# A grouped convolution and an FFN on one Trainium2 core: three quarters of z by Strassen's seven products, in a new order of every engine's work, with y's block sums on GpSimd

## The chip, the cores and the metric

The kernel runs on one core of one Trainium2 chip (trn2). The metric is device time in microseconds of one execution, as the median of several runs. The profile is of one execution, whose own time stands beside its span in the table below.

## What is computed

x is 64 samples of 64 channels by 1024 positions. A grouped convolution (4 groups, 9 taps) plus a term of the condition and a bias gives y; an FFN is applied to y, and x is added to what comes out. Cut to what matters:

```
y = conv(x, weight, groups=4, padding=4) + (cond @ c_weight.T)[:, :, None] + bias[:, None]
z = y @ W.T + b                         # [64*64 rows, 1024] by [1024, 1024]
u = y @ A[e]                            # 8 experts of rank 16: 128 columns in all
m = sum over e of p[e] * (u[e] @ B[e])
gamma = min(0.5 * norm(z) / (norm(m) + 1e-6), 1)      # norms over the 1024 columns of a row
out = x + z + gamma * m
```

## The kernel before, in words

All matrix products are made in about fp32 precision from pairs: each operand is split into a high part, rounded to the type fp32r, and the rest ("hi" and "lo"), and each product is three matmuls, hi by hi, hi by lo, lo by hi (`three`, L273). ScalarE makes the high parts (copies, L425), VectorE the rests (subtractions, `rest`, L543).

The 64 samples are done in 16 steps of four (`NB`). A step has four groups of channels (g = 0 to 3) and 256 rows of y, in two tiles of 128 (w = 0, 1). For each group:

- SyncE loads the group's x (`load_group`), GpSimd makes two differences of it (`differ`, L759), ScalarE and VectorE split the 128x768 result (`x_high`, `x_low`).
- TensorE's `conv` (L280) makes three sums of 256 columns, three matmuls each: one that both halves share (`odd_ps`) and one for each half (`conv_ps`).
- VectorE adds the bias to the shared one (L552), adds that to the halves (L558), transposes (`turn_y`, L566), and with ScalarE splits y into `yT_hi` and `yT_lo` (`y_high`, `y_low`).

From y, TensorE makes per step `u` (24 matmuls of 256 columns), z in four banks' worth, one for each tile w and half h of the 1024 columns (8 chunks of K, 24 matmuls of 512 columns each, 96 a step), and `m` for each tile (6 matmuls of 512 columns). VectorE adds b to z (`z_bias`, L597), ScalarE squares and sums z and m (`square_z`, `square_m`), GpSimd adds z to x (`add_x`, L746) and takes the roots of the sums (`roots`, L752), VectorE works out gamma and finishes the tile (`finish`, L614: three tiny instructions and one of 128x1024), SyncE stores it.

The order of work on each engine is written out by hand, in a `step` function per engine that is run in a hardware loop; each engine works in order, and semaphores tie them. TensorE's step t makes u, z and m of the rows of step f = t-1 with the four convs of step t put between:

```
def step(t, par, turn):                 # TensorE, L347-363; z(f, fp, w, h, part)
    u(f, fp); z 0,0 parts 0-2; conv(t, 0); z 0,0 part 3; z 0,1 parts 0-2
    conv(t, 1); z 0,1 part 3; m(f, 0); z 1,0 parts 0-1; conv(t, 2)
    z 1,0 parts 2-3; conv(t, 3); z 1,1 parts 0-3; m(f, 1)
```

Steps 0 and 1 (the head) are written out apart, with the loading and splitting of W (`w_low`, `first_z`), and the last step f = 15 has no convs.

Of the kernel before, what the change touches and what calls it, by code (L numbers as in the profile page):

```python
# [24 lines left out]
ODD, EVEN = NB * I, NB * (I + 1)  # L25
RAW = EVEN + 3 * ODD
WARM = 46


def build(nc, x, xc, rows, toep, ffn_w, ffn_b, ffn_a, ffn_bm, out):  # L30
# [5 lines left out]
    LAST = W2 * STEPS - 1  # L36
    WCH = 4 * H

    with ExitStack() as ctx:
# [13 lines left out]

        row_add = sb("row_add", [P, G, N])
        b_rows = sb("b_rows", [P, O])
        x_in = sb("x_in", [P, 2, RAW])
        x_keep = sb("x_keep", [P, 2, W2, L])
        odd_part = sb("odd_part", [P, NB, I])
        y = sb("y", [P, 2, NB, J])
        yt = sb("yt", [P, 2, NB, J])  # L60
        zb = sb("zb", [P, W2, O])
        squares = sb("squares", [P, O // 2])
        stage = sb("stage", [P, 4, 2 * (EVEN + ODD)])

        half = sb("half", [P, 2])
        ssq = sb("ssq", [P, W2, 2])
        ssq_half = sb("ssq_half", [P, 1])
# [8 lines left out]
        OG = P // S  # L76
# [5 lines left out]
        toep_nat = zb[:, :, :].rearrange("p w o -> p (w o)")[:, 0:G * 3 * P].rearrange("p (g c m) -> p g c m", g=G, c=3)  # L82
        a_nat = stage[:, 3, 0:O]
        b_nat = stage[:, 1, 0:O]
        w_nat = [stage[:, 0, 0:O], stage[:, 1, 0:O], stage[:, 2, 0:O], x_keep[:, 1, 0, :], x_keep[:, 1, 1, :],
                 x_keep[:, 0, 0, :], x_keep[:, 0, 1, :], stage[:, 0, 0:O]]

        z_ps = ctx.enter_context(nc.psum_tensor("z_ps", [P, H, BANK], F32))
        m_ps = ctx.enter_context(nc.psum_tensor("m_ps", [P, H, BANK], F32))
        conv_ps = [ctx.enter_context(nc.psum_tensor(f"conv_ps{i}", [P, 2, NB, I], F32)) for i in range(2)]  # L90
        odd_bank = ctx.enter_context(nc.psum_tensor("odd_ps", [P, 2, NB, I], F32))
        odd_ps = odd_bank[:, 0, :, :]
        side = ctx.enter_context(nc.psum_tensor("side", [P, BANK], F32))
# [784 lines left out]
```

## Time and profile before

| | |
|---|---|
| median of 3 runs | 539.21 us (537.73 to 540.06) |
| the profiled execution's own time | 538.0 us |
| its span, first to last instruction | 535.9 us |
| mean granted clock of TensorE | 0.994 of full |
| TensorE busy | 520.8 us (97%), 2777 matmuls |
| VectorE busy | 347.6 us (65%) |
| ScalarE busy | 184.8 us (34%) |
| GpSimd busy | 209.8 us (39%) |
| DMA | 56.98 MB, 106 GB/s on average |

The busy time of an engine is what its instructions took; durations of consecutive instructions overlap a little, so the distance from one start to the next is the better price of one in a row of many. The time outside the span (538.0 - 535.9 = 2.1 us) is launch and end. "DVE" is VectorE, "ACT" ScalarE, "POOL" GpSimd, "PE" TensorE's matmuls, "PEld" its weight loads.

### The profile page before, as it was taken

Reading aid. Unit: us, or ns where it says so; the run is one execution under the profiler, and the core shown is the slowest. Engines: PE = TensorE matmul, PEld = TensorE weight load, DVE = VectorE, ACT = ScalarE, POOL = GpSimd, SP = SyncE. Lnnn points to the kernel's source line nnn. Section 1 sums busy time; section 2 is a strip of 40 time slices with the busy share of each in tenths; the row PEclk is TensorE's granted clock in tenths of the full one; section 3 lists DMA queues with packets and bytes.
Section 4 is the critical chain, followed back from the end, with each engine's and each line's share of the span. In section 5 each row is a group of like instructions: output and inputs, shape, how many; then the busy total and the mean of one; then the engine's idle time right before and its main releaser. Section 6 shows DMA issues by size and latency. Waiting matters only on the chain.

```text
span 535.9 us, 8074 instructions
## 1 busy us (share of the span) xinstructions
PE 520.8 (97%) x2777; PEld 449.2 (84%) x2777; DVE 347.6 (65%) x543; ACT 184.8 (34%) x292; POOL 209.8 (39%) x196
## 2 busy tenths in 40 slices
PE   7789999999999999999999999999999999999994
PEld 7677888888888888888888888888888888888883
DVE  5998485784747667474775748577474767748423
ACT  6463343323433323342332424332243332333211
POOL 2673444243444325344233544324344432533220
PEclk9989999999999999999999999999999999999998
DMA  8715242231414223132231413223141422331101
GB/s 282 313 41 194 82 157 80 100 119 59 157 39 154 82 83 132 59 131 65 105 130 47 169 44 133 79 98 118 59 159 38 156 80 98 118 99 63 54 21 58
DMA packets 20892, 56.98 MB, mean 106 GB/s; under 512 B 2320, under 2 KB 2960, under 8 KB 20880
## 3 DMA queue, kind: packets, MB, share of 16 engines
q1 hardware_dynamic: 20880, 56.83, 30.3%
q8 instruction: 6, 0.10, 0.1%
q14 instruction: 6, 0.05, 0.0%
HBM read 40.05 MB, written 16.78 MB: 106 GB/s over the span
## 4 chain that ended last, share of the span: by engine, by line
PE 91%; DVE 5%; issue 3%; POOL 1%; ACT 0%; DVEq 0%; POOLq 0%
PE z_ps L276 62%; PE conv_ps L276 8%; PE side L276 8%; PE m_ps L276 8%; PE odd_ps L276 4%; PE m_ps L340 1%; DVE yT_lo L543 1%; DVE wt_lo L543 1%; DVE xs_lo L543 1%; POOL x_keep L749 0%; DVE yt L566 0%; DVE y L578 0%; DVE a_lo L543 0%; DVE y L558 0%; PE side L359 0%
## 5 line engine op out<-in xcount | busy, mean ns | idle before, releaser
L276 PE MATMUL z_ps<-wt_hi,yT_hi 128*128 128x512 f32 x512 | 200.3, 391 | 3.7 <-DVE yT_lo L543 3.7
L762 POOL TENSOR_TENSOR x_in<-x_in 128x256 f32<-128x256 f32 x120 | 100.9, 863 | 259.7 <-DMA x_in<-in_xc 259.7
L276 PE MATMUL z_ps<-wt_lo,yT_hi 128*128 128x512 f32 x512 | 200.1, 391 | 0.0
L276 PE MATMUL z_ps<-wt_hi,yT_lo 128*128 128x512 f32 x512 | 199.2, 389 | 0.0
L276 PEld LDWEIGHTS z_ps<-wt_hi,yT_hi 128*128 128x128 f32 x512 | 96.4, 188 | 22.1 <-POOL wt_lo L769 2.4
L276 PEld LDWEIGHTS z_ps<-wt_hi,yT_lo 128*128 128x128 f32 x512 | 96.2, 188 | 20.6
L276 PEld LDWEIGHTS z_ps<-wt_lo,yT_hi 128*128 128x128 f32 x512 | 96.4, 188 | 17.0
L425 ACT ACTIVATE xs_hi<-x_in 128x768 fp32r<-128x768 f32 (+1 forms) x62 | 52.1, 841 | 149.5 <-PE conv_ps L276 143.5
L749 POOL TENSOR_TENSOR x_keep<-x_keep,zb 128x1024 f32<-128x1024 f32 x29 | 70.7, 2438 | 32.3 <-DVE zb L599 32.3
L425 ACT ACTIVATE yT_hi<-yt 128x512 fp32r<-128x512 f32 x64 | 40.5, 633 | 121.1 <-DVE yt L566 121.1
L543 DVE TENSOR_TENSOR xs_lo<-x_in,xs_hi 128x768 fp32r<-128x768 f32 (+1 forms) x62 | 72.4, 1168 | 5.0 <-ACT xs_hi L425 4.8
L605 DVE TENSOR_SCALAR den<-norms 128x1 f32<-128x1 f32 x32 | 4.6, 145 | 103.9 <-POOL norms L757 103.5
L543 DVE TENSOR_TENSOR yT_lo<-yt,yT_hi 128x512 fp32r<-128x512 f32 x64 | 50.1, 783 | 16.7 <-ACT yT_hi L425 10.5
L451 ACT ACTIVATE squares<-zb 128x1024 bf16<-128x1024 f32 x31 | 32.8, 1058 | 55.6 <-DVE zb L599 51.9
L599 DVE TENSOR_TENSOR zb<-z_ps,b_rows 128x512 f32<-128x512 f32 x60 | 40.2, 669 | 15.3 <-PE z_ps L276 15.3
L558 DVE TENSOR_TENSOR y<-conv_ps,odd_part 128x512 f32<-128x512 f32 x60 | 41.5, 692 | 9.5 <-PE conv_ps L276 5.4
L566 DVE STREAM_TRANSPOSE yt<-y 128x512 f32<-128x512 f32 x64 | 45.6, 712 | 2.2
L618 DVE SCALAR_TENSOR_TENSOR x_keep<-m_ps,gamma,x_keep 128x1024 f32<-128x1024 f32 x31 | 39.8, 1284 | 1.1
L552 DVE TENSOR_TENSOR odd_part<-odd_ps,row_add 128x256 f32<-128x256 f32 x60 | 25.1, 418 | 22.6 <-PE odd_ps L276 22.5
L276 PE MATMUL conv_ps<-xs_hi,toep_hi 128*128 128x256 f32 x136 | 39.0, 287 | 0.7 <-DVE toep_lo L543 0.7
L276 PE MATMUL conv_ps<-xs_lo,toep_hi 128*128 128x256 f32 x136 | 38.7, 285 | 0.0
L276 PE MATMUL conv_ps<-xs_hi,toep_lo 128*128 128x256 f32 x136 | 38.7, 285 | 0.0
(67 smaller groups left out, 628.6 us busy)
## 6 DMA issues: line engine op xcount, KB each, us to landing
x_keep<-in_x SPq DMA_DIRECT2D x32, 512.0 KB, 3.8
x_in<-in_xc SPq DMA_DIRECT2D x62, 258.0 KB, 2.7
out<-x_keep SPq DMA_DIRECT2D x31, 512.0 KB, 2.6
stage<-in_w SPq DMA_DIRECT2D x4, 512.0 KB, 6.3
x_keep<-in_w SPq DMA_DIRECT2D x4, 512.0 KB, 10.5
stage<-in_xc SPq DMA_DIRECT2D x2, 258.0 KB, 5.3
zb<-in_toep SPq DMA_DIRECT2D x4, 128.0 KB, 4.7
b_rows<-in_b SPq DMA_DIRECT2D x1, 512.0 KB, 9.4
```

Source lines behind the costliest of these rows:

```text
L276: mm = pe.matmul(ps, a, b, start=(first and i == 0 and k == 0), stop=(last and i == len(pairs) - 1 and k == 2))
L340: pe.matmul(bank[:, 0:P], warm[:, :], warm[:, :], start=True, stop=True)
L425: return act.activation(dst, src, ACT.Copy)
L451: act.activation(squares[:, :].bitcast(BF16), zb[:, w, :], ACT.Square, accum_out=ssq[:, w, 0:1]).then_inc(squared, 1)
L543: return dve.tensor_tensor(dst, whole, high.bitcast(F32), ALU.subtract)
L552: dve.tensor_tensor(odd_part[:, :, :], odd_ps, row_add[:, g, bass.ds(t * NB, NB)].unsqueeze(2).to_broadcast([P, NB, I]), ALU.add).then_inc ...
L558: dve.tensor_tensor(y[:, g % 2, :, :].rearrange("p n (s i) -> p s n i", s=2), conv_ps[g % 2][:, :, :, :], odd_part[:, :, :].unsqueeze(1).t ...
L566: dve.transpose(yt[:, g % 2, :, :].rearrange("p n j -> p (n j)"), y[:, g % 2, :, :].rearrange("p n j -> p (n j)")).then_inc(y_turned, 1)
L599: dve.tensor_tensor(half_of(zb[:, w, :], h), z_ps[:, h, :], half_of(b_rows, h), ALU.add).then_inc(z_biased, 1)
L618: dve.scalar_tensor_tensor(x_keep[:, par, w, :], m_ps[:, :, :].rearrange("p h c -> p (h c)"), gamma[:, w:w + 1], x_keep[:, par, w, :], ALU ...
L749: pool.tensor_tensor(x_keep[:, par, w, :], x_keep[:, par, w, :], zb[:, w, :], ALU.add).then_inc(x_added, 1)
L762: pool.tensor_tensor(differences(t, g, s), even_blocks(t, g)[:, :, s:s + I], odd_blocks(t, g), ALU.subtract).then_inc(differences_ready, 1)
```

## The change

For z, chunks 0 to 5 of K are taken as a 2 by 2 block product (tile w by K half of three chunks, K half by column half h), and done by the seven products of Strassen's scheme in Winograd's form instead of eight; chunks 6 and 7 stay plain. That holds for the rows of f = 2 to 15; f = 0 and f = 1 stay plain. What that brings with it:

- Blocks of W are combined once (T1, T2, T3, N4: 12 pieces of 256 KB loaded again, `sum_t` on GpSimd, `t_high`, `t_low`), during steps 0 and 1.
- Per step four block sums of y (S1 to S4), in two halves (g0 = 0, 1): GpSimd's `sums`, four instructions of 128x192 each, then `s_high` on ScalarE (128x768) and `s_low` on VectorE (128x768). The raw sums have one buffer, `s_raw`.
- z has four banks. ScalarE seeds a bank (with b, or with a product made in another bank, `pass_on`), and TensorE adds onto it. Six such 128x512 copies a step: `pass_on` three times, `seed_e`, `keep_e`, `seed_a`.
- There is one bank for the convolution. ScalarE's `seed` writes the shared sum plus the bias into it (four instructions of 128x128 with a pointer bias), TensorE's `conv_rest` adds onto it, VectorE's `turn_y` transposes straight from it. VectorE's additions at L552 and L558 are gone. `conv` is cut into `conv_odd` and `conv_rest`.
- `y_high` and `y_low` are two instructions each per group (384 and 128, or 192 and 320 columns).
- VectorE's `z_bias` is gone; it adds two of the banks to x (`add_z`) and gathers the other two from the bank and a kept part (`gather_z`), and GpSimd adds these to x (`add_zb`, 128x512). Squares of z are of 128x512 each.
- The order of the work on all engines is new, step f's products come in TensorE's step t = f+1 as before, and m(f, 1) slides into the next step. The store queue is reordered to match.

The diff, cut to the steps and what they call:

```diff
+    def product(bank, left, right):
+        return onto(z_ps[:, bank, :], [(*left(i), *right(i)) for i in range(SU)])
...
     def step(t, par, turn):
+        f, r = t - 1, t - 3
+        pe.wait_ge(y_lo_ready, 4 * f + 2)
+        pe.wait_ge(z_seeded[0], f + 1)
+        product(0, y_of(par, 0, 0), w_of(B11)).then_inc(p1_done, 1)
+        m(f - 1, 1)
+        conv_odd(t, 0)
+        pe.wait_ge(z_seeded[1], f + 1)
+        product(0, y_of(par, SU, 0), w_of(B21))
+        plain(f, par, 0, 0).then_inc(z_done[0], 1)
+        conv_rest(t, 0)
+        u(f, par)
+        pe.wait_ge(s_lo_ready, 2 * r + 2)
+        product(1, s_of(S2), t_of(T2)).then_inc(p6_done, 1)
+        pe.wait_ge(e_seeded, r + 1)
+        product(0, s_of(S1), t_of(T1)).then_inc(p5_done, 1)
+        pe.wait_ge(u_lo_ready, f + 1)
+        conv_odd(t, 1)
+        pe.wait_ge(z_seeded[2], f + 1)
+        product(2, s_of(S3), t_of(T3)).then_inc(p7_done, 1)
+        conv_rest(t, 1)
+        conv_odd(t, 2)
+        product(1, s_of(S4), w_of(B22))
+        plain(f, par, 0, 1).then_inc(z_done[1], 1)
         m(f, 0)
+        conv_rest(t, 2)
+        conv_odd(t, 3)
+        pe.wait_ge(z_seeded[3], f + 1)
+        product(2, y_of(par, SU, 1), w_of(N4))
+        plain(f, par, 1, 0).then_inc(z_done[2], 1)
+        conv_rest(t, 3)
+        plain(f, par, 1, 1).then_inc(z_done[3], 1)
+
...
+    def seed(t, g):
+        act.wait_ge(odd_done, odd_count(t, g))
+        act.wait_ge(y_turned, group_count(t, g) - 1)
+        for n in range(NB):
+            put = act.activation(conv_bank(t, g)[:, n, :, :],
+                                 odd_ps[:, n, :].unsqueeze(1).to_broadcast([P, 2, I]), ACT.Identity,
+                                 bias=row_add[:, g, bass.ds(t * NB + n, 1)])
+        put.then_inc(conv_seeded, 1)
...
+    def pass_on(src, dst, done, f):
+
+        act.wait_ge(done, f - 1)
+        act.wait_ge(z_squared[dst], f)
+        copy(z_ps[:, dst, :], z_ps[:, src, :]).then_inc(z_seeded[dst], 1)
...
+    def seed_e(f):
+        act.wait_ge(z_squared[0], f + 1)
+        act.wait_ge(b_differs, 1)
+        copy(z_ps[:, 0, :], half_of(b_rows, 1)).then_inc(e_seeded, 1)
+
+    def keep_e(f):
+        act.wait_ge(p5_done, f - 1)
+        act.wait_ge(z_squared[3], f)
+        copy(e_kept[:, :], z_ps[:, 0, :]).then_inc(e_ready, 1)
+
+    def seed_a(f):
+        act.wait_ge(e_ready, f - 2)
+        copy(z_ps[:, 0, :], half_of(b_rows, 0)).then_inc(z_seeded[0], 1)
...
     def step(t, par, turn):
         f = t - 1
...
+        pass_on(0, 1, p1_done, f)
+        if is_step(t, 3):
+            y_high(f, par, 3)
+        square_bank(f - 1, 2)
+        seed(t, 0)
+        s_high(f, 1)
+        if not is_step(t, 3):
+            square_zb(f - 1, 1)
+        square_m(f - 1, 1)
+        square_bank(f, 0)
         u_high(f)
+        seed_e(f)
         x_high(t, 2)
+        y_high(t, 1 - par, 0)
+        pass_on(1, 2, p6_done, f)
+        keep_e(f)
+        seed(t, 1)
+        pass_on(2, 3, p7_done, f)
+        seed(t, 2)
+        seed_a(f + 1)
         x_high(t, 3)
+        y_high(t, 1 - par, 1)
+        square_zb(f, 0)
         square_m(f, 0)
+        seed(t, 3)
         if more:
             x_high(t + 1, 0)
+        y_high(t, 1 - par, 2)
+        s_high(t, 0)
         if more:
             x_high(t + 1, 1)
+        y_high(t, 1 - par, 3)
+
...
+    def s_low(f, g0):
+        dve.wait_ge(s_hi_ready, 2 * f + g0 - 3)
+        place, high = (v[:, :, :, :].rearrange("p j i (n g0 o) -> p g0 (j i) n o", n=NB, g0=2)[:, g0]
+                       for v in (s_lo, s_hi))
+        rest(place, s_raw[:, :, :, :, :].rearrange("p j i n o -> p (j i) n o"), high).then_inc(s_lo_ready, 1)
...
+    def gather_z(f, w):
+        dve.wait_ge(z_done[2 * w + 1], f + 1)
+        dve.wait_ge(e_ready, f - 1)
+        other = 3 - 2 * w
+        dve.wait_ge(x_added[other], f + w)
+        dve.wait_ge(z_squared[other], f + w)
+        dve.tensor_tensor(zb[:, :], z_ps[:, 2 * w + 1, :], e_kept[:, :], ALU.add).then_inc(zb_ready, 1)
...
     def step(t, par, turn):
         f = t - 1
...
+        if not is_step(t, 3):
+            add_z(f - 1, 1 - par, 2, turn + par - 1)
+            gather_z(f - 1, 1)
+        y_low(f, par, 3)
+        x_low(t, 1)
+        s_low(f, 1)
+        add_z(f, par, 0, turn)
+        turn_y(t, 0)
         u_low(f)
+        finish(f - 1, 1 - par, 1)
         x_low(t, 2)
+        y_low(t, 1 - par, 0)
+        turn_y(t, 1)
+        gather_z(f, 0)
         x_low(t, 3)
+        y_low(t, 1 - par, 1)
+        turn_y(t, 2)
+        finish(f, par, 0)
+        y_low(t, 1 - par, 2)
+        turn_y(t, 3)
         if more:
             x_low(t + 1, 0)
+        s_low(t, 0)
+
...
+    def sums(f, g0):
+
+        done = 8 * f + 4 * g0 - 16
+        one, two = (yt[:, s, :, :].rearrange("p n (k o) -> p k n o", k=KT) for s in (g0, 2))
+        pool.wait_ge(y_turned, group_count(f, 2 + g0))
+        if not is_step(4 * (2 * f + g0), 16):
+            pool.wait_ge(s_lo_ready, 2 * f + g0 - 4)
+        pool.tensor_tensor(s_raw[:, S1], two[:, 0:SU], two[:, SU:PLAIN], ALU.add).then_inc(s_steps, 1)
+        pool.tensor_tensor(s_raw[:, S3], one[:, 0:SU], two[:, 0:SU], ALU.subtract).then_inc(s_steps, 1)
+        pool.wait_ge(s_steps, done + 1)
+        pool.tensor_tensor(s_raw[:, S2], s_raw[:, S1], one[:, 0:SU], ALU.subtract).then_inc(s_steps, 1)
+        pool.wait_ge(s_steps, done + 3)
+        pool.tensor_tensor(s_raw[:, S4], one[:, SU:PLAIN], s_raw[:, S2], ALU.subtract).then_inc(s_steps, 1)

     def w_low(k):
...
+    def roots(f, w, squares_of_m=0):
+        for h in range(H):
+            pool.wait_ge(z_squared[2 * w + h], f + 1)
+        pool.wait_ge(m_squared, W2 * f + w + 1 + squares_of_m)
+        pool.tensor_tensor(ssq[:, w, 0:2], ssq[:, w, 0:2], ssq[:, w, 2:4], ALU.add).then_inc(z_summed, 1)
+        pool.wait_ge(z_summed, W2 * f + w + 1)
+        pool.tensor_tensor(norms[:, w, :], ssq[:, w, 0:2], half[:, :], ALU.pow).then_inc(norms_ready, 1)
...
     def step(t, par, turn):
         f = t - 1
...
+        sums(f, 1)
+        if not is_step(t, 3):
+            add_zb(f - 1, 1 - par, 1, turn + par - 1)
+        differ(t, 2)
+        roots(f - 1, 1)
+        differ(t, 3)
         if more:
             differ(t + 1, 0)
+        add_zb(f, par, 0, turn)
+        sums(t, 0)
         roots(f, 0)
+        if more:
+            differ(t + 1, 1)
+
```

## Rows read from the trace of the kernel before

**Rows 1.** Busy time of each engine; the chain that ended last, by engine (the page)

```profile
PE 520.8 (97%) x2777; PEld 449.2 (84%) x2777; DVE 347.6 (65%) x543; ACT 184.8 (34%) x292; POOL 209.8 (39%) x196
PE 91%; DVE 5%; issue 3%; POOL 1%; ACT 0%; DVEq 0%; POOLq 0%
```

**Rows 2.** The copy u_hi, once a step: duration ns min/median/max, first and last start us

```profile
L425 ACT ACTIVATE u_hi<-side x15: 375/384/385, 59.3 to 504.2; 128x256 fp32r<-128x256 f32 x15
```

**Rows 3.** Waits of PE: us in total, times, longest

```profile
PE z_ps L276 <- DVE yT_lo L543: 3.7, 2, 2.0
...
PE odd_ps L276 <- DVE xs_lo L543: 0.7, 1, 0.7
```

**Rows 4.** Timeline of PE: start us, us, instruction

```profile
260.56 0.28 PE L276 MATMUL odd_ps<-xs_lo,toep_hi 128*128 128x256 f32 x1
260.67 0.28 PE L276 MATMUL odd_ps<-xs_hi,toep_lo 128*128 128x256 f32 x1
...
263.13 0.39 PE L276 MATMUL m_ps<-pb_lo,u_hi 128*128 128x512 f32 x1
263.36 0.39 PE L276 MATMUL m_ps<-pb_hi,u_lo 128*128 128x512 f32 x1
...
267.21 0.28 PE L276 MATMUL odd_ps<-xs_hi,toep_lo 128*128 128x256 f32 x1
```

**Rows 5.** Chain of waits in the head: start us, us, what

```profile
41.90 0.96 DVE xs_lo L543
54.88 1.53 PE m_ps L276 x6
56.41 2.86 PE side L276 x24
```

**Rows 6.** Groups of ACT by line and form: busy us, mean ns

```profile
L425 ACT ACTIVATE xs_hi<-x_in 128x768 fp32r<-128x768 f32 x60 | 50.9, 848 | 146.1 <-PE conv_ps L276 143.5 <-POOL x_in L762 2.6
L425 ACT ACTIVATE yT_hi<-yt 128x512 fp32r<-128x512 f32 x64 | 40.5, 633 | 121.1 <-DVE yt L566 121.1
L490 ACT ACTIVATE stage<-stage,small 128x1024 f32<-128x1024 f32 x1 | 1.1, 1136 | 0.0
L425 ACT ACT_TABLE_LOAD x1 | 1.3, 1283 | 0.7 <-PEq L868 0.7
```

**Rows 7.** Timeline of DVE: start us, us, instruction, idle before

```profile
254.40 0.15 DVE L605 TENSOR_SCALAR den<-norms 128x1 f32<-128x1 f32 x1 [6.78 <-POOL norms L757]
...
255.04 1.28 DVE L618 SCALAR_TENSOR_TENSOR x_keep<-m_ps,gamma,x_keep 128x1024 f32<-128x1024 f32 x1
...
258.65 0.71 DVE L566 STREAM_TRANSPOSE yt<-y 128x512 f32<-128x512 f32 x1
259.29 0.65 DVE L599 TENSOR_TENSOR zb<-z_ps,b_rows 128x512 f32<-128x512 f32 x1
260.06 0.69 DVE L543 TENSOR_TENSOR yT_lo<-yt,yT_hi 128x512 fp32r<-128x512 f32 x1
260.67 0.95 DVE L543 TENSOR_TENSOR xs_lo<-x_in,xs_hi 128x768 fp32r<-128x768 f32 x1
261.54 0.42 DVE L552 TENSOR_TENSOR odd_part<-odd_ps,row_add 128x256 f32<-128x256 f32 x1
...
264.90 1.45 DVE L543 TENSOR_TENSOR xs_lo<-x_in,xs_hi 128x768 fp32r<-128x768 f32 x1
267.64 0.42 DVE L552 TENSOR_TENSOR odd_part<-odd_ps,row_add 128x256 f32<-128x256 f32 x1 [1.30 <-PE odd_ps L276]
```

**Rows 8.** Timeline of POOL: start us, us, instruction, idle before

```profile
250.03 1.33 POOL L762 TENSOR_TENSOR x_in<-x_in 128x256 f32<-128x256 f32 x2 [3.83 <-DMA x_in<-in_xc]
251.32 2.39 POOL L749 TENSOR_TENSOR x_keep<-x_keep,zb 128x1024 f32<-128x1024 f32 x1
253.66 0.70 POOL L757 TENSOR_TENSOR norms<-ssq,half 128x2 f32<-128x2 f32 x1
264.45 2.43 POOL L762 TENSOR_TENSOR x_in<-x_in 128x256 f32<-128x256 f32 x2 [10.09 <-DMA x_in<-in_xc]
```

More of the change, by code:

```diff
@@ L272, in _, with three @@
         def _(pe):
-            def three(ps, pairs, first=True, last=True):
+            def three(ps, pairs, first=True, last=True, seeded=False):
                 for i, (lh, ll, rh, rl) in enumerate(pairs):
@@ L368, in _ @@
                 first_z(0, 0, part)
-            for part in range(3):
+            for part in range(2):
                 first_z(1, 0, part)
             pe.wait_ge(sum_ready, 1)
-            conv(1, 0)
+            conv_odd(1, 0)
+            first_z(1, 0, 2)
+            conv_rest(1, 0)
+            conv_odd(1, 1)
             first_z(1, 0, 3)
-            conv(1, 1)
+            conv_rest(1, 1)
+            first_z(0, 1, 0)
+            conv_odd(1, 2)
+            first_z(0, 1, 1)
+            conv_rest(1, 2)
@@ L375, in _ @@
+            conv_odd(1, 3)
+            first_z(0, 1, 2)
+            conv_rest(1, 3)
             pe.wait_ge(a_ready, 1)
             u(0, 0)
[L377 to L380 removed]
             first_z(0, 1, 3)
+            for part in range(3):
+                first_z(1, 1, part)
             pe.wait_ge(pb_ready, 1)
             m(0, 0)
[L384 to L386 removed]
@@ new lines, in _ @@
+            pe.wait_ge(e_seeded, r + 1)
+            product(0, s_of(S1), t_of(T1)).then_inc(p5_done, 1)
+            pe.wait_ge(z_seeded[2], f + 1)
+            product(2, s_of(S3), t_of(T3)).then_inc(p7_done, 1)
+            product(1, s_of(S4), w_of(B22))
+            plain(f, par, 0, 1).then_inc(z_done[1], 1)
+            m(f, 0)
+            rows = slice(P, 2 * P)
+            for h, bank in enumerate((conv_ps[:, :], odd_side[:, :])):
+                mm = three(bank, [(u_hi[:, rows], u_lo[:, rows], half_of(pb_hi, h), half_of(pb_lo, h))])
@@ new lines, in _ @@
+            loop(act, step)
+            f = LAST
+            pass_on(0, 1, p1_done, f)
+            square_bank(f - 1, 2)
+            s_high(f, 1)
+            square_zb(f - 1, 1)
+            square_m(f - 1, 1)
+            square_bank(f, 0)
+            seed_e(f)
+            u_high(f)
+            pass_on(1, 2, p6_done, f)
+            keep_e(f)
+            pass_on(2, 3, p7_done, f)
+            square_zb(f, 0)
+            square_m(f, 0)
+            act.wait_ge(z_squared[1], f + 1)
+            act.wait_ge(m_squared, W2 * f + 1)
```

972 lines of the change are left out of this document (563 added, 409 removed).

## The prediction

> **What bounds the kernel now.** The page first: TensorE is busy 97% of the span and the chain that ended last runs 91% on it [rows 1]; VectorE, GpSimd and ScalarE have 35 to 66% to spare. Then the period: `u_hi` is made once a step, and from the first of the 15 to the last are 14 steps in 444.9 us, 31.78 us each [rows 2]. The waits of TensorE are a few us, all in the head [rows 3]. Its timeline gives the prices: from start to start 0.227 us for a matmul of 512 columns and 0.119 for one of 256 (the duration shown is longer, as they overlap) [rows 4]. A step has 108 of the first and 60 of the second: 24.5 + 7.1 = 31.6, so the steady part is TensorE's column count and nothing else. The head is different: there the chain goes through VectorE (its split of x, the last, at 41.9) and the rows of f = 0 are through at 56.4 [rows 5].
>
> **What TensorE does after.** In f = 2 to 15, 72 matmuls of 512 columns become 63: 9 x 0.227 = 2.04 us a step less. Nothing else of it changes: the conv has the same nine matmuls a group, and adding onto a seeded bank costs what accumulating costs. Its floor is 31.78 - 2.04 = 29.74 us a step. (A weight load goes with each matmul, and as before hides beside one of 512.) In f = 1, three chunks of u lie apart and are done in two pieces: nine more matmuls, at half of 0.119 each, 0.5 us.
>
> **Whether the others keep up, by load.** ScalarE: its copies fit 0.2 us + 0.00084 an element (0.633 for 512, 0.848 for 768 [rows 6]), and start about 0.09 before the last one ends. A step: 4 splits of x 3.0, 8 parts of y 2.3, 16 seeds of 128 elements (0.31 by that line, 0.08 more for a pointer operand, which the scaled copy of 128x1024 shows beside the line's 1.06 [rows 6]) 4.8, six bank copies 3.2, two `s_high` 1.5, squares and the rest 6: 21 of 29.74 us, where it was 11.5 (184.8 over 16 [rows 1]). VectorE from start to start: a transpose 0.64, y's rest 0.61, x's rest 0.87 [rows 7]; a step has 4, 4 (in two parts, 0.7) and 4, four z instructions at 0.6, two `s_low` at 0.9, two finishes at 1.92, u: 17.3, and some 4 more where GpSimd interferes; it was 21.7 with interference. The bias additions that go (0.42 and 0.69, four times) pay for `s_low`. GpSimd: 0.07 us + 0.0023 an element undisturbed (0.665 for 256, 2.39 for 1024 [rows 8]): a block sum of 192 elements 0.51. A step has eight differences 5.3, eight sums 4.1, two adds of 512 2.5, roots 1.7: 13.6. By load all fit, so what counts is the order.
>
> **The order, against TensorE's slots.** I lay TensorE's step end to end (a product of nine matmuls is 2.04 us, a plain part or an m 1.36, conv_odd 0.36, conv_rest 0.71, u 2.9): p1 to 2.0, m to 3.4, conv_odd 0 to 3.8, A12 product and plain to 7.2, conv_rest 0 to 7.9, u to 10.7, p6 to 12.8, p5 to 14.8, conv_odd 1 to 15.2, p7 to 17.2, conv_rest 1 to 17.9, conv_odd 2 to 18.3, the fourth product and plain to 21.7, m to 23.1, conv_rest 2 to 23.8, conv_odd 3 to 24.2, N4 and plain to 27.6, conv_rest 3 to 28.3, plain to 29.7. Another engine starts about 0.3 after a slot's end (odd_ps: last start 267.21, slot end 267.33, VectorE 267.64 [rows 4, 7]).
> ScalarE's deadlines: `pass_on` after p1 2.3 to 2.9, wanted at 3.8. seed_e: bank 0 is done at 7.2, `add_z` and the square end near 9, then `u_high` stands ahead of it and waits for u (11.0 to 11.4); seed_e to 12.0, wanted at 12.8. `pass_on` after p6 to 13.7, wanted at 15.2. `keep_e` to 15.7, seed of conv 1 to 17.0, wanted at 17.2: the tightest. The other two seeds have over 1 us. SyncE: the store of tile 0 stands behind two loads, but its buffer is wanted only 25 us later. None of these costs anything, with 0.2 us for slips; if that cover is gone, each late tenth is a tenth a step.
>
> **The one closed chain.** On VectorE `finish(f,0)` waits for GpSimd's roots; roots stand on GpSimd behind `sums(t,0)`, which wait for `turn_y(t,2)`; and behind `finish` on VectorE are queued y's rest 2, `turn_y(t,3)` and the x rest on which the next step's first conv waits (behind them `s_low` too, and ScalarE's last y split ahead of the next `pass_on`). From conv_odd 0 (at 3.4) round to itself: TensorE to the end of the second bank 18.3; 0.3; gather 0.6, x's rest 0.9 to 1.4 (GpSimd's `add_zb` runs beside it: 0.95 alone, 1.45 beside GpSimd's pair [rows 7, 8]), y's rest 0.7, transpose 0.7; four sums 2.1; roots 0.9 (a tiny add, then the power at 0.70 [rows 8]); finish 1.92 (254.40 to 256.32 [rows 7]); y's rest 0.7, transpose 0.7, x's rest 0.95; 0.15. Sum 28.9 to 29.4 undisturbed. No row has a sum with runs of 16 elements, or a tiny add: their bounds are 0.51 (the line) and 1.21 a sum (half of the disturbed pair [rows 8]), 0.1 and 0.7 for the add. That makes 28.9 to 32.8; a quicker chain gains nothing, as 29.74 is the floor. VectorE is idle while the sums run, so I take them near the line, 0.6, and get 29.8; with small slips I take **30.2** a step.
> The Trainium skill has a rule against this change (SBUF — State Buffer, two separate sides): a GpSimd op that reads SBUF and a VectorE op with two SBUF inputs exclude each other for the whole instruction. By it the sums for g0 = 1, which run beside VectorE's rests, could each stand behind one, about 4 us later; their products have that slack, so by it the sum would stay, unless it also meets the closed chain.
>
> **Head and end.** Head: T1 to N4 need 12 loads of 256 KB more on SyncE's queue (3 MB; the loads of W and x that they stand before are wanted steps later), about 16 us of GpSimd, 6 each of ScalarE and VectorE; TensorE has f = 1's 31.8 us for that and p6 of step 3 is first to want them; I find them ready near 80 of 86. VectorE, the head's chain, loses twelve bias additions (about 7 us of work); the first conv waits for a seed (0.6) and row_add, 1.1 later. I take 2.4 us less, bounds 6 less and 3 more. The end (last bank, roots, two half stores) has the same links in another order; I leave it as it is, within 1 us either way.
>
> **The sum**, against the execution's 538.0: 13 steps of 30.2 instead of 31.78 -20.5; the last one, without convs and at its floor, -2.0; f = 1 +0.5; head -2.4: -24.4, 513.6. The median is 1.2 above that execution, so I forecast **515**.
>
> **The rivals.**
> (1) The seeds are late: no row shows ScalarE copying within PSUM or its step with 45 instructions. If each costs 0.3 more, `keep_e`, four seeds and the tight slot slip by about 1 us a step: 31.2, 528. For it: 0.2 us of slack; against: ScalarE is never the last in a row of before. 0.1.
> (2) The closed chain is somewhat longer, sums near 0.85 each: 31.2 as well, 528. 0.12.
> (3) Slower: the sums meet the interference and the dear end of the bounds. 1.21 each and 0.7 for the add give 32.8: 13 x 2.6 = 34 more than forecast, 549. Break-even is a period of 32.1 (the 24.4 us over 13 steps, above 30.2), which with the slips is sums of about 1.1. For it: pairs at 2.43 instead of 1.33. Against: VectorE waits just there. 0.09.
> (4) It doesn't get the saving: ScalarE's new function (Identity) needs another table than Copy and Square. One load takes 1.28 [rows 6]; eight changes a step are 10.3 us on ScalarE, over 31 us a step with waits on top: 530 to 560. The trace of before has one load for Copy and Square. The Trainium skill (ScalarE: Activation LUTs, table sets) says that cheap functions, identity and copy among them, are in every set; by it this falls away. 0.01.
> (5) Less than forecast: all keeps to 29.74 and the head gives its 6: 13 x 0.46 and 3.6 less, 505. In the forecast's range.
>
> **Numbers.** Forecast 0.68, (1) 0.1, (2) 0.12, (3) 0.09, (4) 0.01. Low end 504, just under (5). The high end takes in (1) and (2) and 4 more for the head: 532. 0.5% (2.7 us) is about what a measurement can tell from no change; (1) and (2) fail by a part to be faster. Faster 0.87, same 0.03, slower 0.1.
>
> **What would show it.** Right: u's copies 30.0 to 30.4 us apart; 63 + 24 z matmuls a step, TensorE's waits under 0.6 a step; `den` waiting for the roots, and the roots starting right behind the sums; the first z product of step 3 near 86. Wrong: a block sum over 0.9, TensorE waiting for `xs_lo` or for `z_ps` seeds by over 1 us a step, more than one table load, or a wait for T1 to N4.

## The result, and the profile after

The changed kernel takes 530.45 us (median of 4 runs, 529.99 to 531.26) against 538.55 for the kernel before in the same comparison (4 runs): 8.1 us less, a ratio of 0.985 (95% interval 0.982 to 0.988). That is faster, clear of the noise and by less than 2%, and inside the range, but a third of the 24.4 us that the sum had. Set against the profiled execution, the forecast's span was 511.5 us (513.6 less the 2.1 outside it) and the measured one is 528.9: 17.4 us have to be found.

The page of the kernel after, its busy times:

```profile
PE 497.1 (94%) x2614; PEld 422.0 (80%) x2614; DVE 342.5 (65%) x514; ACT 331.3 (63%) x788; POOL 273.8 (52%) x349
```

TensorE has 163 matmuls and 23.7 us of busy time less than in [rows 1] (14 x 9 = 126 of them are z's, and 53 are warming matmuls at the start, against 16 small ones more), and it is busy 94% instead of 97% of the span. So the work that was to go is gone, and idle time has come. The copy `u_hi` again marks the steps, from f = 2 on (duration in ns, first and last start):

```profile
L597 ACT ACTIVATE u_hi<-odd_side x14: 384/384/384, 105.2 to 505.5; 128x256 fp32r<-128x256 f32 x14
```

13 distances in 400.3 us are 30.79 each, where [rows 2] had 31.78. (The last of them has no conv in it, 1.07 shorter, so a full step is 30.87.) By the forecast's own terms this first copy comes at 97.3 (step 3 at 86.3, u's end 10.7 on, 0.3) and the 13 distances take 391.5 (13 x 30.2 - 1.07). So 7.9 of the 17.4 us are lost ahead of 105.2, **8.8** in the steps, 0.7 at the end. (The 86.3 is taken from the order of before and has m(1, 1) done already, and the 10.7 us behind it hold it again. Without that 1.4 us the mark is due at 95.9: by the work done, 9.3 us are lost ahead of it, and the end is 0.7 quicker than forecast.)

**The steps.** The waits of TensorE (us in total, times, longest), to be held against [rows 3]:

```profile
PE odd_side L356 <- DVE xs_lo L860: 9.4, 12, 0.8
PE z_ps L356 <- DVE y_lo L860: 7.3, 2, 4.5
PE conv_ps L356 <- ACT conv_ps L615: 4.8, 3, 2.9
```

The first is new: once a step, for the x rest of the first conv. In TensorE's timeline (start us, us, instruction, idle before) it stands like this:

```profile
281.44 0.39 PE L356 MATMUL m_ps<-pb_hi,u_lo 128*128 128x512 f32 x1
282.65 0.39 PE L356 MATMUL odd_side<-xs_hi,toep_hi 128*128 128x256 f32 x1 [0.82 <-DVE xs_lo L860]
```

The next start should come 0.227 after 281.44 and comes 1.21 after it: 0.98 us a step idle. That x rest ends the closed chain. Here it is from the second bank's gather to the wait of the next step, VectorE's timeline and then GpSimd's:

```profile
301.41 0.69 DVE L918 TENSOR_TENSOR zb<-z_ps,e_kept 128x512 f32<-128x512 f32 x1 [2.96 <-PE z_ps L356]
302.01 0.95 DVE L860 TENSOR_TENSOR xs_lo<-x_in,xs_hi 128x768 fp32r<-128x768 f32 x1
302.88 1.85 DVE L860 TENSOR_TENSOR y_lo<-yt,y_hi 128x384 fp32r<-128x384 f32 x2
304.66 0.70 DVE L876 STREAM_TRANSPOSE yt<-conv_ps 128x512 f32<-128x512 f32 x1
308.89 0.15 DVE L923 TENSOR_SCALAR den<-norms 128x1 f32<-128x1 f32 x1 [3.53 <-POOL norms L1085]
...
309.53 1.28 DVE L937 SCALAR_TENSOR_TENSOR x_keep<-m_ps,gamma,x_keep 128x1024 f32<-128x1024 f32 x1
310.97 0.76 DVE L860 TENSOR_TENSOR y_lo<-yt,y_hi 128x192 fp32r<-128x192 f32 x2 [0.16 <-DVE x_keep L937]
311.93 0.72 DVE L876 STREAM_TRANSPOSE yt<-conv_ps 128x512 f32<-128x512 f32 x1 [0.20 <-DVE y_lo L860]
312.57 0.92 DVE L860 TENSOR_TENSOR xs_lo<-x_in,xs_hi 128x768 fp32r<-128x768 f32 x1
```

```profile
302.24 1.87 POOL L1101 TENSOR_TENSOR x_keep<-x_keep,zb 128x512 f32<-128x512 f32 x1 [2.44 <-DVE zb L918]
305.53 0.60 POOL L1110 TENSOR_TENSOR s_raw<-yt 128x192 f32<-128x192 f32 x1 [1.42 <-DVE yt L876]
306.09 0.59 POOL L1111 TENSOR_TENSOR s_raw<-yt 128x192 f32<-128x192 f32 x1
306.65 0.60 POOL L1113 TENSOR_TENSOR s_raw<-s_raw,yt 128x192 f32<-128x192 f32 x1
307.33 0.60 POOL L1115 TENSOR_TENSOR s_raw<-yt,s_raw 128x192 f32<-128x192 f32 x1
307.88 0.20 POOL L1083 TENSOR_TENSOR ssq<-ssq 128x2 f32<-128x2 f32 x1
308.16 0.70 POOL L1085 TENSOR_TENSOR norms<-ssq,half 128x2 f32<-128x2 f32 x1
...
309.54 0.74 POOL L1094 TENSOR_TENSOR x_in<-x_in 128x256 f32<-128x256 f32 x1
```

Read it as links from start to start, beside the forecast's terms (the conv that the chain begins with starts at 282.65, and the next one at 313.54):

| link | forecast | measured |
|---|---|---|
| TensorE to the second bank, hand-over | 18.6 | 18.76 |
| gather | 0.6 | 0.60 |
| x rest and y rest 1, GpSimd's `add_zb` beside them | 1.6 to 2.1 | 0.87 + 1.78 = **2.65** |
| transpose, hand-over to GpSimd | 0.7 | 0.87 |
| four sums | 2.4 | 2.35 |
| roots, hand-over | 0.9 | 1.01 |
| finish | 1.92 | 2.08 |
| y rest 2 | 0.7 | 0.96 |
| transpose | 0.7 | 0.64 |
| x rest, hand-over to TensorE | 1.1 | 0.97 |
| together | 29.2 to 29.7 (29.8 taken) | 30.89 |

The sums are as quick as forecast. The pair of y rests costs 1.85 here and 0.75 where nothing runs beside it. The three rows at 302 say how: the x rest (302.01 to 302.96) and `add_zb` overlap, and the add, 1.25 by the forecast's line for GpSimd, takes 1.87, ending 1.15 after the x rest; then the y rests, from 302.88, end 0.62 after the add. Each seems to stand still until the other is done. The other links make up the remaining 0.6: five of them are 0.11 to 0.26 over, mostly at hand-overs, and three 0.05 to 0.13 under. The finish, which reads PSUM, isn't hit: it takes 1.28 as in [rows 7], though a GpSimd difference runs beside it.

**The head.** TensorE by stretches (PE busy, PEld, DVE, ACT, POOL, granted clock, DMA share, GB/s):

```profile
0.00:20.00 20.00, 12.78 (x69) 9.77 (x70) 9.98 (x19) 13.06 (x23) 6.92 (x10) 0.87 0.70 221
20.00:40.00 20.00, 14.33 (x72) 11.60 (x71) 18.41 (x18) 13.04 (x26) 14.32 (x12) 0.96 0.98 354
```

VectorE is busy 18.4 of 20 us between 20 and 40, and the DMA engines 98%: by the GB/s of the two traces, 3 MB more than before are moved in the first 40 us. The first z product starts after 4.5 us of idleness, and the clock is at the lower of its two levels (1.2 GHz): six matmuls of 512 columns 0.43 apart. The rest of y that it waits for (`y_lo`, VectorE) waits itself for ScalarE, which works without a gap from 10.68 to 18.2:

```profile
14.88 0.76 DVE L860 TENSOR_TENSOR y_lo<-yt,y_hi 128x384 fp32r<-128x384 f32 x2 [1.20 <-ACT y_hi L597]
```

TensorE's timeline, with every wait of over 1 us from here to step 3:

```profile
15.79 0.76 PE L356 MATMUL z_ps<-w_hi,y_hi 128*128 128x512 f32 x1 [4.52 <-DVE y_lo L860]
16.35 0.63 PE L356 MATMUL z_ps<-w_lo,y_hi 128*128 128x512 f32 x1
16.77 0.63 PE L356 MATMUL z_ps<-w_hi,y_lo 128*128 128x512 f32 x1
...
29.86 0.47 PE L356 MATMUL z_ps<-w_hi,y_hi 128*128 128x512 f32 x1 [2.79 <-DVE y_lo L860]
...
40.04 0.38 PE L356 MATMUL conv_ps<-xs_hi,toep_hi 128*128 128x256 f32 x1 [2.92 <-ACT conv_ps L615]
...
58.83 0.39 PE L356 MATMUL z_ps<-w_hi,s_hi 128*128 128x512 f32 x1
...
67.91 0.39 PE L356 MATMUL conv_ps<-xs_hi,toep_hi 128*128 128x256 f32 x1 [1.56 <-ACT conv_ps L615]
...
93.67 0.39 PE L356 MATMUL z_ps<-w_hi,y_hi 128*128 128x512 f32 x1
```

At 58.83 f = 1 begins, where the forecast had 54.0 (56.41 less 2.4): 4.8 us, and 6.2 with m(0, 1), which is still to come here and was done at 56.41 before. At 93.67 step 3 begins, 34.8 later, where the forecast had 32.3 (31.78 and 0.5): 2.6 us more, of it 1.56 the wait at 67.91. Another part is u of f = 1: 18 matmuls of 128 columns from 69.80 to 71.76.

```profile
69.80 0.22 PE L410 MATMUL odd_side<-s_hi,a_hi 128*128 128x128 f32 x1
...
71.65 0.27 PE L410 MATMUL odd_side<-y_hi,a_lo 128*128 128x128 f32 x1
71.76 0.33 PE L410 MATMUL odd_side<-y_hi,a_hi 128*128 128x256 f32 x1
```

That is 0.111 each, hardly less than one of 256 columns: 2.0 us for what nine of those did in 1.07.

### The profile page after: what moved, and what is told of

It reads as the page before. It is cut to its first block and busy times, and to the rows that moved or that the text cites. A ratio compares the mean times of both kernels' runs of the same rounds, so it can differ in the third digit from the quotient of the medians.

```text
span 528.9 us, 8830 instructions
## 1 busy us (share of the span) xinstructions
PE 497.1 (94%) x2614; PEld 422.0 (80%) x2614; DVE 342.5 (65%) x514; ACT 331.3 (63%) x788; POOL 273.8 (52%) x349
## 5 line engine op out<-in xcount | busy, mean ns | idle before, releaser
L615 ACT ACTIVATE conv_ps<-odd_side,row_add 128x128 f32<-128x128 f32 x240 | 66.6, 343 | 34.8 <-DVE yt L876 33.8
L1101 POOL TENSOR_TENSOR x_keep<-x_keep,zb 128x512 f32<-128x512 f32 x28 | 52.3, 1868 | 59.9 <-DVE zb L918 59.9
L860 DVE TENSOR_TENSOR y_lo<-yt,y_hi 128x384 fp32r<-128x384 f32 (+3 forms) x124 | 72.1, 621 | 4.8 <-ACT y_hi L597 2.8
L356 PE MATMUL z_ps<-w_hi,y_hi 128*128 128x512 f32 x156 | 62.5, 401 | 8.3 <-DVE y_lo L860 7.3
L356 PE MATMUL z_ps<-w_lo,y_hi 128*128 128x512 f32 x156 | 61.5, 394 | 0.0
L356 PE MATMUL z_ps<-w_hi,y_lo 128*128 128x512 f32 x156 | 61.3, 393 | 0.0
L356 PE MATMUL z_ps<-wc_hi,y_hi 128*128 128x512 f32 x128 | 50.0, 391 | 0.0
L356 PE MATMUL z_ps<-wc_lo,y_hi 128*128 128x512 f32 x128 | 50.0, 390 | 0.0
L356 PE MATMUL z_ps<-wc_hi,y_lo 128*128 128x512 f32 x128 | 49.8, 389 | 0.0
L356 PE MATMUL z_ps<-t_hi,s_hi 128*128 128x512 f32 x126 | 49.4, 392 | 0.0
```

The costliest lines, as they stand in the source:

```text
L356: mm = pe.matmul(ps, a, b, start=(first and i == 0 and k == 0), stop=(last and i == len(pairs) - 1 and k == 2), skip_group_check=seeded)
L615: put = act.activation(conv_bank(t, g)[:, n, :, :], odd_ps[:, n, :].unsqueeze(1).to_broadcast([P, 2, I]), ACT.Identity, bias=row_add[:, g, ...
L860: return dve.tensor_tensor(dst, whole, high.bitcast(F32), ALU.subtract)
L1101: pool.tensor_tensor(kept, kept, zb[:, :], ALU.add).then_inc(x_added[2 * w + 1], 1)
```

## The experiments

All are made from the changed kernel and change only what their diff shows. "Distance" is the mean of the 13 distances between the copies of `u_hi` from f = 2 on (30.79 in the changed kernel), "first mark" the first of these copies (105.2). The kernel before took 538.2 to 539.2 us beside them. Times are medians of four executions for roots_first, sums_dve and head_both, and of one execution for all others; the distances are of one execution each. The steps repeat to some hundredths of a us, the head doesn't: in the five runs that change nothing ahead of it (roots_first, root_in_chain, root_beside, small_add, mm_beside) the first mark lies anywhere from 104.3 to 106.2, so a gain or loss in the head of 1 us in one execution shows nothing.

### Is it the closed chain, and which link?

**Roots ahead of the sums** (nothing is left out; only GpSimd's order changes, so the sums leave the chain):

```diff
                 add_zb(f, par, 0, turn)
-                sums(t, 0)
                 roots(f, 0)
+                sums(t, 0)
```

> GpSimd takes the roots of (f, 0) before the block sums of step t, not behind them. Theory (the closed chain through sums and roots sets the period, 30.9 us in the changed kernel): finish(f, 0) no longer waits for turn_y(t, 2) and 2.35 us of sums, so the chain falls below TensorE's 29.74 and the period comes to 29.7 to 30.0; over 13 steps 12 to 15 us less than the changed kernel's 530.5, so 515 to 519. Rival A (ScalarE's seeds are late): the period stays at 30.9 and the time at 530. Rival B (a second chain, through the one buffer of raw sums, is nearly as long): a period of 30.4 or so, 524.

Measured: 516.28 us, a ratio of 0.958 (0.956 to 0.961) to before; its span is 514.5, 14.4 us less than that of the changed kernel. The distance is 29.68.

```profile
L597 ACT ACTIVATE u_hi<-odd_side x14: 384/384/386, 105.3 to 491.1; 128x256 fp32r<-128x256 f32 x14
```

VectorE's timeline at the same place: `den` no longer waits, and the finish is through before the y high parts arrive.

```profile
298.11 0.70 DVE L876 STREAM_TRANSPOSE yt<-conv_ps 128x512 f32<-128x512 f32 x1
298.85 0.15 DVE L923 TENSOR_SCALAR den<-norms 128x1 f32<-128x1 f32 x1
```

So the 30.8 was the chain's, and with it open TensorE sits on its floor: with the last, shorter distance allowed for, (385.8 + 1.07) / 13 = 29.76, where the forecast had 29.74. The y pair still takes 1.85 (at 296.33) and all of ScalarE's seeds are in place: nothing else holds the steps.

**A root more, in the chain and beside it.** One more power of 128x2 into a spare tile, either between sums and roots or ahead of `add_zb`, where GpSimd has time:

```diff
+        spare_root = sb("spare_root", [P, 2])
...
+                pool.tensor_tensor(spare_root[:, :], half[:, :], half[:, :], ALU.pow)   # root_beside: here
                 add_zb(f, par, 0, turn)
                 sums(t, 0)
+                pool.tensor_tensor(spare_root[:, :], half[:, :], half[:, :], ALU.pow)   # root_in_chain: here
                 roots(f, 0)
```

> One more tiny power of 128x2 (0.70 us, to a tile that nobody reads) on GpSimd between the sums of step t and the roots of (f, 0). Theory: it lies in the closed chain, so each of the 13 steps is 0.65 to 0.70 us longer: a period of 31.55 and a span 8.5 to 9.1 us above 528.9, 538. Rivals (ScalarE's seeds, or TensorE's columns, set the period): GpSimd has 12 us to spare a step, so nothing changes, 529.

> The same power of 128x2, but ahead of add_zb(f, 0), where GpSimd waits for VectorE's gather in any case. Theory: the chain does not hold it; the period stays 30.9 and the span 529, within 1. Rival (GpSimd's load as such is the bound): as much longer as with the one in the chain, 538.

Measured: in the chain 538.39 us, distance 31.45 (+0.66 for an instruction that takes 0.70); beside it 531.74 and 30.79 (+0.00); its time is higher by the first mark alone, at 106.2. GpSimd's load is the same in both, so its place counts and not its load, and the chain has no slack.

**A narrow `add_zb`** (it adds 32 of the 512 columns, so 480 columns of z are missing in the output of each half that goes this way):

```diff
-                kept = half_of(x_keep[:, par, w, :], 1)
-                pool.tensor_tensor(kept, kept, zb[:, :], ALU.add)
+                kept = half_of(x_keep[:, par, w, :], 1)[:, 0:32]
+                pool.tensor_tensor(kept, kept, zb[:, 0:32], ALU.add)
```

> GpSimd adds only 32 of the 512 columns of zb to x (the output then lacks z in the other 480 columns of the second half of each row); all else is the same. In the changed kernel y's rest of group 1 takes 1.85 us for its pair beside this add, and 0.75 alone. Theory (the two exclude each other at the shared port, and that lies in the closed chain): the pair falls to about 0.75, the period by 1.1 to about 29.8, the span by 13 to 14, to 515. Rival (the pair is slow for another reason, its own access pattern): the pair stays at 1.85 and the span at 529.

Measured: 517.16 us, distance 29.77. The sums stay in the chain; what went is the collision. VectorE and then GpSimd, at the place of the rows above:

```profile
295.52 0.95 DVE L860 TENSOR_TENSOR xs_lo<-x_in,xs_hi 128x768 fp32r<-128x768 f32 x1
296.39 0.81 DVE L860 TENSOR_TENSOR y_lo<-yt,y_hi 128x384 fp32r<-128x384 f32 x2
```

```profile
295.75 0.83 POOL L1101 TENSOR_TENSOR x_keep<-x_keep,zb 128x32 f32<-128x32 f32 x1 [3.02 <-DVE zb L918]
```

The y pair is 0.81 instead of 1.85, 1.04 less, and the chain needs 30.89 - 1.04 = 29.85. The full steps are 29.86 apart: the chain still sets them, a tenth over the floor. The add of 32 columns is telling in itself. Its work is 0.14 by the line of the forecast, and it takes 0.83, from 295.75 to 296.58, just past the end of the x rest (296.47). It waited for all of that instruction. The Trainium skill (SBUF — State Buffer, two separate sides) says this of a GpSimd op and a VectorE op with two SBUF inputs: the one that is first has the port for its whole instruction. By that rule the y pair stands still until the add is through, instead of both running slower; these rows and those at 302 agree, in both directions.

**Three matmuls more on TensorE**, in the part of the step that the chain runs through, and in the part that it doesn't (chunk 7 is counted twice in one bank of z):

```diff
-                plain(f, par, 0, 0).then_inc(z_done[0], 1)
+                classical(f, par, 0, 0, (6, 7, 7)).then_inc(z_done[0], 1)   # mm_in_chain
...
-                plain(f, par, 1, 1).then_inc(z_done[3], 1)
+                classical(f, par, 1, 1, (6, 7, 7)).then_inc(z_done[3], 1)   # mm_beside
```

> Chunk 7 is taken twice in the plain part of bank 0 (three more matmuls of 512 columns, 0.68 us; the output counts that chunk twice there), in the stretch of TensorE's step that the closed chain runs through. Both theories (closed chain, TensorE's columns): 0.68 us more a step, the span at 529 + 9 = 538.

> The same three matmuls more, but in the plain part of bank 3, the last thing of TensorE's step, behind which TensorE waits about 0.8 us for xs_lo in every step. Theory (closed chain): the wait takes them in, the period stays within 0.1 of 30.9 and the span within 2 of 529. Rival (TensorE's columns or seeds that follow TensorE set the period): 0.68 a step, 538, as with the one in the chain.

Measured: in the chain 539.16 us, distance 31.42 (+0.63, three matmuls at 0.227 are 0.68); beside it 530.10 and 30.79, no change, and TensorE's wait for the x rest is all but gone:

```profile
PE odd_side L356 <- DVE xs_lo L860: 0.6, 4, 0.2
```

Three more matmuls a step for nothing: TensorE isn't the bound at the end of its step. Both together fit the chain's way through TensorE, from the first conv to the second bank.

### The sums on VectorE

The other way to get the sums off GpSimd's chain: they stand on VectorE, before the finish and after `gather_z` (nothing is left out).

```diff
                 turn_y(t, 2)
+                sums(t, 0)
                 finish(f, par, 0)
...
                     gather_z(f - 1, 1)
+                sums(f, 1)
                 y_low(f, par, 3)
```

> The block sums of y on VectorE instead of GpSimd, at the same places of the order (sums of step t behind turn_y(t, 2), those of g0 = 1 ahead of y's rest of group 3); nothing else is changed, so GpSimd takes the roots of (f, 0) right behind add_zb. Theory (sums and roots in the closed chain): four sums on VectorE are about 1.2 us from start to start and the roots are ready before, so the chain loses 2 us and the period is TensorE's, 29.7 to 29.9: 515 to 518, as with the roots first. Rival (VectorE is then too full: 2.4 us a step more, and its rests come late elsewhere): a period of 30.3 or more, over 523.

Measured: 527.79 us, 0.980 of before (0.978 to 0.982), distance 30.62. The expectation of the chain theory (515 to 518) missed by 10 us, the rival's held: another wait took the place of the first.

```profile
PE odd_side L410 <- DVE y_lo L860: 9.3, 11, 1.1
```

VectorE's timeline of one step before that wait:

```profile
281.76 0.68 DVE L918 TENSOR_TENSOR zb<-z_ps,e_kept 128x512 f32<-128x512 f32 x1
282.36 0.35 DVE L950 TENSOR_TENSOR s_raw<-yt 128x192 f32<-128x192 f32 x1
282.62 1.45 DVE L951 TENSOR_TENSOR s_raw<-yt 128x192 f32<-128x192 f32 x1
284.00 0.79 DVE L953 TENSOR_TENSOR s_raw<-s_raw,yt 128x192 f32<-128x192 f32 x1
284.83 0.77 DVE L955 TENSOR_TENSOR s_raw<-yt,s_raw 128x192 f32<-128x192 f32 x1
285.52 0.75 DVE L860 TENSOR_TENSOR y_lo<-yt,y_hi 128x192 fp32r<-128x192 f32 x2
```

The four take 3.2 us ahead of the last y rest, for which `u` waits (PE at 286.33, 0.81 late). Undisturbed each is 0.35, as the first; the other three stand beside GpSimd's `add_zb` and its two differences:

```profile
282.52 1.34 POOL L1120 TENSOR_TENSOR x_keep<-x_keep,zb 128x512 f32<-128x512 f32 x1 [6.87 <-DVE zb L918]
283.82 0.76 POOL L1110 TENSOR_TENSOR x_in<-x_in 128x256 f32<-128x256 f32 x1
284.66 0.73 POOL L1113 TENSOR_TENSOR x_in<-x_in 128x256 f32<-128x256 f32 x1
```

The sum at 282.62 ends 0.21 after the add, the one at 284.00 0.21 after the first difference. It is the same collision three times, 1.8 us of the 3.2. So on VectorE the sums pay it, and on GpSimd, in the chain, they don't (0.60 each at 305.53): what was wrong with them there was only their order against the roots.

### The head

**More warming.** The changed kernel opens with 8 and 8 matmuls into a scratch bank, where the kernel before had 46 and 23; the prediction put no price on that. With the old numbers:

```diff
-            keep_warm(WARM)
+            keep_warm(46)
...
-            keep_warm(WARM)
+            keep_warm(23)
```

> The head's warming matmuls back to 46 and 23 instead of 8 and 8. The granted clock of the first 20 us is 0.87 in the changed kernel and 1.00 before, and the first convs start 0.21 us apart instead of 0.12. Theory 1 (the lower clock is part of why the rows of f = 0 are through at 58.8 and not at 54): clock 1.0, f = 0 through 1 to 3 us earlier, span 526 to 528. Theory 2 (the head hangs on ScalarE, VectorE and the loads): within 0.5 of 529, or later where the warming itself delays the first conv, as it takes 5 us.

Measured: 532.15 us (span 530.3), first mark 106.4. The granted clock is 1.00 in the first 20 us, but 0.83 in the next 20 (0.96 in the changed kernel), with a slow stretch behind the wait for `y_lo`:

```profile
31.36 0.77 PE L356 MATMUL z_ps<-w_hi,y_hi 128*128 128x512 f32 x1 [2.79 <-DVE y_lo L860]
31.92 0.63 PE L356 MATMUL z_ps<-w_lo,y_hi 128*128 128x512 f32 x1
32.35 0.63 PE L356 MATMUL z_ps<-w_hi,y_lo 128*128 128x512 f32 x1
```

That the warming moved the stretch there isn't shown, as roots_first, with the warming of the changed kernel, has one in the same place:

```profile
29.25 0.76 PE L356 MATMUL z_ps<-w_hi,y_hi 128*128 128x512 f32 x1 [2.80 <-DVE y_lo L860]
```

The gain of 1 to 3 us that was to come with the clock didn't: the theory that the missing warming was what the head lost falls. (The convs that start 0.21 apart in the changed kernel are those from 18.48 on; the first, at 7.03, are 0.12 apart.)

**Roots of f = 0 ahead of two sums of W blocks** on GpSimd:

```diff
             sum_t(0)
             differ(2, 1)
-            sum_t(1)
             pool.wait_ge(consts_set, 2)
             roots(0, 0)
+            sum_t(1)
             differ(2, 2)
-            sum_t(2)
             roots(0, 1)
+            sum_t(2)
```

> In the head GpSimd takes the roots of f = 0 before sum_t(1) and sum_t(2), not behind them. In the changed kernel the second conv of step 2 waits 1.56 us for a seed that stands behind finish(0, 0), which waits for those roots until 62.6. Theory: that wait goes, and the span is 1.2 to 1.6 less, 527.5. Rival: sum_t is later by as much as the roots wait, GpSimd then stands idle until m of tile 0 is squared (59.5), and the T blocks come too late for step 3: no gain or a loss of up to 5.

Measured: 532.27 us, first mark 106.7. The wait at 67.91 is gone and u of f = 1 comes 1.9 earlier (70.8 instead of 72.7), but in its place `conv_ps` waits 2.24 us for its seed at 86.76, and behind that wait the clock is at its lower level for a while (0.50 from 88 to 90 us). So more than the gain is given back. That is the size that the rival had; its way, W blocks too late for step 3, is not what TensorE waits for.

**Order of the loads, and y's high parts earlier**, each on top of roots ahead of sums:

```diff
             sp.wait_ge(x_lo_ready, G)                # loads_order, SyncE
-            for w in range(W2):
-                load_x(0, 0, w)
+            load_x(0, 0, 0)
             for g in range(2, G):
                 load_group(1, g)
+            sp.dma_start(b_nat, ffn_bm).then_inc(b_loaded, 16)   # was ahead of the wait
+            load_x(0, 0, 1)
...
             w_high(0)                                # y_early, ScalarE
+            y_high(0, 0, 0)
+            y_high(0, 0, 1)
             seed_z(0, 0)
             first_high(2)
-            y_high(0, 0, 0)
             first_seed(2)
             first_high(3)
-            y_high(0, 0, 1)
             first_seed(3)
```

> On the kernel with the roots first (span 514.5): in the head, SyncE loads groups 2 and 3 of step 1 ahead of the weights bm and of tile 1 of x. In the changed kernel they are issued at 26.9 behind 4.5 MB with the DMA engines at 98% and land 9 us later; TensorE then waits 2.9 us at 40.0 for the seed that stands behind this group's split on ScalarE. Theory (loads are late in the head): the wait at 40 shrinks by 1.5 to 3 us, u_hi of f = 2 comes 1 to 3 us before 105.3, the span is 512 to 513.5. Rival (VectorE, 92% busy from 20 to 40, holds the head): the wait moves elsewhere and the span stays at 514.5 within 0.7.

> On the kernel with the roots first (span 514.5): in the head, ScalarE makes the high parts of y's groups 0 and 1 ahead of the seed of bank 0 and of the splits of x's groups 2 and 3, for which it waits on loads. In the changed kernel TensorE idles 4.5 us before the first z product at 15.8, and then runs at half clock for some us. Theory (ScalarE's order in the head delays y): the first z product comes at 13 to 14, the slow stretch there goes, the span is 1 to 3 less. Rival (the head is held by VectorE's order and the loads later on): u_hi of f = 2 at 105 within 0.7, span 514.5.

> Both orders of the head together, with the roots first. Theory: the two gains add if they are real, 2 to 5 us off 516.3, so 511 to 514. Rival: none of it is kept, 516.

Measured: loads in another order 518.54 us (span 516.7), first mark 107.5 (2.2 later than with roots ahead alone): the wait near 39 shrinks from 1.46 to 0.47, but m then waits 1.74 for the late b at 56.83 and 1.30 at 66.93. Neither the theory nor the rival had a loss. y's high parts earlier: 515.00 us in one execution (span 513.2), first mark 104.0, 1.3 earlier, which is just below the 104.3 to 106.2 of unchanged heads, so the gain isn't shown; the first z product starts at 13.81, where TensorE next waits 2.2 for a weight's rest from GpSimd and 3.9 for `y_lo`. Both: 518.01 us (517.6 to 519.7, against 515.4 to 516.8 with roots ahead alone; 0.963 of before, 0.961 to 0.965), first mark 106.9. Both expectations for this one missed too (511 to 514, 516): whatever y's parts win, with the loads in this order the kernel is 1.7 us slower than with roots ahead alone.

## Why the forecast had the floor and the chain, and three times the gain

**The floor: right.** 29.74 us a step forecast, 29.76 measured once the chain is open. Nine matmuls fewer a step are worth what they should be, and the seeded banks cost nothing.

**ScalarE and the table: right.** ScalarE ends no wait of TensorE in steps 3 to 15, and one of 1.0 us at 498.88, at the start of the last. A seed of 128 elements takes 0.343 us, four take 1.11 (1.2 forecast), a bank copy 0.58 (0.63 forecast). There is one table load, as before. Rivals (1) and (4) didn't come.

**The closed chain: found, with too low a price.** The step that failed is the term for `add_zb` beside VectorE, "x's rest 0.9 to 1.4" and "y's rest 0.7". The prediction saw that `add_zb` runs there, and gave the collision 0.5 us at the x rest, after the 1.45 of [rows 7]. But the x rest was first and lost nothing; the y rests came behind the whole add, 1.05 us more than their rows. small_add shows the price in place: 1.04 off the pair, 1.03 off a full step (30.89 to 29.86). The rest of the surplus is 0.6 us in small parts against 0.4 taken for slips. Together 30.87 instead of 30.2, and as root_in_chain and mm_in_chain show, every tenth over the floor is paid in full, 13 times: 8.8 of the 17.4 us. The sentence that the sum "would stay, unless it also meets the closed chain" had the answer in it; the place where it meets the chain was not looked for. Worked out from the row of `add_x` in [rows 8], half of 2.39 is 1.2 us for the add, and 29.8 - 0.5 + 1.2 with 0.4 for slips is 30.9.

**Rival (2) was near in its numbers and not in its cause.** It forecast a period of 31.2 and 528 us with sums at 0.85; the sums took 0.60 and 0.67 on average. Rival (3), with sums at 1.21, fell too.

**What would show it.** `den` waits for the roots, the roots start right behind the sums: both seen. TensorE's waits under 0.6 a step: not, 0.98. The copies of u 30.0 to 30.4 apart: not, 30.9. The first z product of step 3 near 86: not, 93.67. The sign of error named there, waits for `xs_lo`, is the one that came, though each is just under the 1 us.

**f = 1: too low.** 0.5 us was for nine more matmuls "at half of 0.119 each". They run at 0.111 each, so they cost 0.9; a wait of 1.56 for a conv seed comes with them. f = 1 is 2.6 us over the forecast in all.

**The head: the wrong sign.** -2.4 was forecast (bounds -6 and +3); f = 1 begins 2.4 later instead, 4.8 off, and with the m(0, 1) that is still to come f = 0 is through 3.8 later, outside the bounds. The step that failed took VectorE's twelve bias additions as time saved. VectorE's busy time in the first 20 us fell by 3.9, from 13.87 to 9.98, but it became waiting: before 15 us VectorE waits for ScalarE's high parts (1.20 at 14.88), and ScalarE, with seeds among its work, has no gap. Later, the loads of x groups 2 and 3 of step 1 are issued at 26.93, behind the last half of W, a, bm and two tiles of x (4 MB from 18.68 on), and GpSimd waits for them until 35.84; the 3 MB for T1 to N4 are issued behind them, from 32.16 on. That the head loses to this crowd is only argued. What the runs show is that no cure tried works: warm46, head_roots and loads_order each shortened one wait and had others in its place, and y_early's first mark is 0.3 below what unchanged heads reach, in one execution. The split of the loss in the head between loads, ScalarE, VectorE and the slower clock stays open.

**What the change could have been.** With the roots ahead of the sums it takes 516.28 us, near the forecast, but not by its sum: the span, 514.5, is 3.0 over the forecast's: a first mark 8.0 late, steps 5.7 quicker (13 x 0.44), and 0.7 more behind the last mark. y_early's 515.00 is one execution, and within 0.4 of the lowest of the four of roots_first (515.38).

## What to carry to other kernels

When the bound is within 3% of the next thing, look for the closed chain (through which instruction does a step wait for itself?), and price each link with what runs beside it: if a GpSimd instruction and a VectorE one with two inputs in SBUF meet, whichever comes second waits until the first is through. What an engine's order puts ahead of a link is part of the chain, so the short instruction that others wait for goes first (here the roots' two instructions, 1.0 us, ahead of four sums, 2.4, for 14 us). And in a head that several engines and the DMA fill nearly whole, a saving on one engine is not time saved until the wait that ends last is shown to be its own, and a gain is not one until it is larger than what the same head varies by from run to run.

## What had not been expected of the hardware

- An add of 128x32 on GpSimd took 0.83 us beside a VectorE subtraction of 128x768, about 0.14 of it its own; mean over 28 was 827 ns.
- Matmuls of 128 columns with a weight load each start 0.111 us apart, those of 256 columns 0.119. The Trainium skill (TensorE: Matmul & The Clock Gate, LDWEIGHTS) prices a weight load by its columns alone, which gives an estimate of 128 / 1.2 = 107 ns; that the load sets the distance of the short ones is not tested here, but their 0.111 fits.
- A 128x192 sum takes 0.60 us on GpSimd and 0.35 on VectorE, but there 0.77 to 1.45 beside GpSimd's work.
- A slow stretch of TensorE (0.43 us a matmul of 512 columns) follows 4.5 us of idleness at 15.79 in the changed kernel and 2.79 us at 31.36 with more warming; the same 2.79 us at 29.86 in the changed kernel brought none, and 2.80 us at 29.25 in roots_first, with the same head, did.
